# Summing the gate with one 32-bit matmul per tile in place of two 16-bit ones

## What was changed

The 16-bit tiles `gate_hi`, `gate_lo` and `tri` go. TensorE sums `gate` itself, in 32 bits, against the triangular matrix as it came in with the constants. VectorE loses 24 roundings, 2 subtractions and 3 copies of the matrix; GpSimd loses 22 subtractions. `gate` is now held until its sum is done. The rest of the order on every engine is as it was.

```diff
-        tri = ring("tri", 3, [P, P], F16)
-        tri_from = [CONST[:, CONST_AT[i]:CONST_AT[i + 1]] for i in (0, 2, 3)]
+        tri = [CONST[:, CONST_AT[i]:CONST_AT[i + 1]] for i in (0, 2, 3)]
-        gate_hi, gate_lo = (ring(k, 2, [P, TILES, P], F16) for k in ("gate_hi", "gate_lo"))
...
             def max_gate(kh):
                 dve.wait_ge(gln_ready, kh + 1)
                 if kh > 1:
-                    dve.wait_ge(gate_lo_ready, kh - 1)
+                    dve.wait_ge(c_done, kh - 1)
                 nc.vector.scalar_tensor_tensor(gate[kh % 2][:], pGV[:, 0], -1.0 / UW, gln[kh % 2][:],
                                                ALU.mult, ALU.max).then_inc(gate_ready, 1)
-
-            def split_gate_hi(kh):
-                dve.wait_ge(gate_ready, kh + 1)
-                if kh > 1:
-                    dve.wait_ge(c_done, kh - 1)
-                nc.vector.tensor_copy(gate_hi[kh % 2][:], gate[kh % 2][:]).then_inc(gate_hi_ready, 1)
...
             def sum_gate(kh, r_before):
                 n = (kh >= KH0) + (kh >= KH0 + NA)
-                pe.wait_ge(gate_lo_ready, kh + 1)
+                pe.wait_ge(gate_ready, kh + 1)
                 if kh > 0:
                     pe.wait_ge(ek_ready, kh)
                 if r_before > 0:
                     pe.wait_ge(r_raw_ready, r_before)
                 for j in range(TILES):
                     o = pC[:, j * P:(j + 1) * P]
-                    nc.tensor.matmul(o, gate_hi[kh % 2][:, j, :], tri[n][:], start=True, stop=False)
-                    last = nc.tensor.matmul(o, gate_lo[kh % 2][:, j, :], tri[n][:], start=False, stop=True)
+                    last = nc.tensor.matmul(o, gate[kh % 2][:, j, :], tri[n], start=True, stop=True)
                 last.then_inc(c_done, 1)
```

More of the change, by code:

```diff
@@ L200, in build @@
             ("wg_done", "head_done", "wraw_ready", "whi_ready", "w_ready", "gb_ready", "e_ready"))
-        tri_ready = [sem(f"tri_ready{n}") for n in range(3)]
         zeroed, q_zeroed, ones_ready = sem("zeroed"), sem("q_zeroed"), sem("ones_ready")
@@ L209, in build @@
         gcap_ready, gln_ready, gate_ready = sem("gcap_ready"), sem("gln_ready"), sem("gate_ready")
-        gate_hi_ready, gate_lo_ready, c_done = sem("gate_hi_ready"), sem("gate_lo_ready"), sem("c_done")
+        c_done = sem("c_done")
         eq_ready, ek_ready, q_done, k_done = sem("eq_ready"), sem("ek_ready"), sem("q_done"), sem("k_done")
@@ L375, in _ @@
             load_weights(1, pool)
-            def split_gate_lo(kh):
-                pool.wait_ge(gate_hi_ready, kh + 1)
-                if kh > 1:
-                    pool.wait_ge(c_done, kh - 1)
-                nc.gpsimd.tensor_tensor(gate_lo[kh % 2][:], gate[kh % 2][:], gate_hi[kh % 2][:],
-                                        ALU.subtract).then_inc(gate_lo_ready, 1)
             def gated_out(g):
@@ L391, in gated_out @@
                 nc.gpsimd.tensor_tensor(og[:, g % PG, :], o_r[g % 2][:], fac[:], ALU.mult).then_inc(og_ready, 1)
[L393 to L398, removed]
+            gated_out(0); gated_out(1); gated_out(2); gated_out(3); gated_out(4); gated_out(5); gated_out(6)
+            gated_out(8); gated_out(9); gated_out(10); gated_out(11); gated_out(12); gated_out(13); gated_out(14)
         @block.scalar
@@ L599, in weights_lo @@
                                                ALU.mult, ALU.subtract).then_inc(w_ready[n], 1)
-            def prepare_sums(n):
-                dve.wait_ge(const_in, DMA)
-                nc.vector.tensor_copy(tri[n][:], tri_from[n]).then_inc(tri_ready[n], 1)
             def prepare_head(n, bank):
@@ L788, in _ @@
                 nc.vector.memset(Qbd[m][:], 0.0).then_inc(q_zeroed, 1)
[L789 to L797, removed]
@@ L798, in _ @@
-            max_gate(8); split_gate_hi(7); cap_exp_r(1); out_r(1); decay_q(6); cap_gate(9); prepare_sums(2); factor_log(0)
-            decay_k(6); split_gate_hi(8); cap_exp_r(2); max_gate(9); mask_scores(2, 0); decay_q(7); split_gate_hi(9)
-            cap_gate(10); decay_k(7); decay_q(8); mask_scores(2, 1); max_gate(10); split_gate_hi(10); decay_k(8); out_r(2)
-            cap_gate(11); cap_exp_r(3); weights_hi(1); factor_log(1); decay_q(9); max_gate(11); mask_scores(3, 0)
-            split_gate_hi(11); mask_scores(3, 1); decay_k(9); cap_gate(12); decay_q(10); max_gate(12); split_gate_hi(12)
@@ L803, in _ @@
[L803 to L822, removed]
+            center(0); prepare_norm(0); center(1); copy_gate_weight(0, pC); weights_hi(0); weights_lo(0); norm_x(0)
@@ new lines, in _ @@
+            norm_x(1); split_lo(0); prepare_norm(1); copy_lo(0); center(2); split_lo(1); cap_gate(0); copy_lo(1)
+            max_gate(0); prepare_head(0, pHead[0]); copy_gate_weight(1, pO); prepare_head(1, pHead[1]); cap_gate(1)
+            norm_x(2); max_gate(1); center(3); decay_k(0); cap_gate(2); decay_q(0); max_gate(2); decay_k(1); decay_q(1)
+            cap_gate(3); split_lo(2); max_gate(3); decay_q(2); norm_x(3); cap_gate(4); decay_k(2); max_gate(4)
+            mask_scores(0, 0); cap_exp_r(0); cap_gate(5); decay_q(3); max_gate(5); mask_scores(0, 1); decay_k(3)
@@ new lines, in _ @@
+            cap_gate(6); split_lo(3); max_gate(6); decay_k(4); out_r(0); cap_gate(7); decay_q(4); mask_scores(1, 0)
+            max_gate(7); decay_q(5); mask_scores(1, 1); cap_gate(8); decay_k(5); max_gate(8); cap_exp_r(1); out_r(1)
+            decay_q(6); cap_gate(9); factor_log(0); decay_k(6); cap_exp_r(2); max_gate(9); mask_scores(2, 0)
+            decay_q(7); cap_gate(10); decay_k(7); decay_q(8); mask_scores(2, 1); max_gate(10); decay_k(8); out_r(2)
+            cap_gate(11); cap_exp_r(3); weights_hi(1); factor_log(1); decay_q(9); max_gate(11); mask_scores(3, 0)
@@ new lines, in _ @@
+            mask_scores(3, 1); decay_k(9); cap_gate(12); decay_q(10); max_gate(12); decay_k(10); out_r(3)
+            factor_log(2); cap_gate(13); decay_q(11); mask_scores(4, 0); max_gate(13); decay_k(11); cap_exp_r(4)
+            mask_scores(4, 1); cap_gate(14); decay_k(12); decay_q(12); factor_log(3); max_gate(14); out_r(4)
+            mask_scores(5, 0); mask_scores(5, 1); cap_gate(15); factor_log(4); decay_q(13); max_gate(15); out_r(5)
+            store(0); cap_exp_r(5); decay_q(14); decay_k(13); factor_log(5); cap_exp_r(6); center(4); decay_k(14)
@@ new lines, in _ @@
+            decay_q(15); mask_scores(6, 0); mask_scores(6, 1); weights_lo(1); cap_exp_r(7); decay_k(15); out_r(6)
+            norm_x(4); factor_log(6); split_lo(4); store(1); mask_scores(7, 0); center(5); store(2); center(6)
+            mask_scores(7, 1); out_r(7); cap_gate(16); last_silu(7); max_gate(16); norm_x(5); cap_gate(17); last_out(7)
+            max_gate(17); decay_q(16); store(3); decay_k(16); cap_gate(18); center(7); split_lo(5); norm_x(6)
+            max_gate(18); mask_scores(8, 0); split_lo(6); decay_q(17); cap_gate(19); decay_k(17); cap_exp_r(8)
@@ new lines, in _ @@
+            out_r(8); max_gate(19); norm_x(7); split_lo(7); decay_k(18); copy_lo(2); mask_scores(9, 0); decay_q(18)
+            cap_gate(20); factor_log(8); max_gate(20); cap_exp_r(9); out_r(9); decay_k(19); decay_q(19)
+            mask_scores(10, 0); cap_gate(21); factor_log(9); cap_exp_r(10); max_gate(21); decay_q(20); decay_k(20)
+            mask_scores(11, 0); out_r(10); cap_gate(22); mask_scores(12, 0); max_gate(22); decay_q(21); cap_exp_r(11)
+            decay_k(21); mask_scores(12, 1); factor_log(10); cap_exp_r(12); out_r(11); cap_gate(23); max_gate(23)
@@ L824, in _ @@
+            mask_scores(13, 0); factor_log(11); decay_q(22); decay_k(22); out_r(12); mask_scores(13, 1)
+            mask_scores(14, 0); cap_exp_r(13); decay_k(23); factor_log(12); out_r(13); decay_q(23); mask_scores(14, 1)
+            cap_exp_r(14); mask_scores(15, 0); store(4); factor_log(13); out_r(14); mask_scores(15, 1); cap_exp_r(15)
+            factor_log(14); store(5); out_r(15); last_silu(15); store(6); last_out(15); store(7); store(8)
         @block.tensor
@@ L1116, in _ @@
             project_k(0); var_x(2); project_q(0); keep_clock(3, pC); project_z(1)
-            pe.wait_ge(tri_ready[0], 1)
+            pe.wait_ge(const_in, DMA)
             sum_gate(0, 0)
@@ L1163, in _ @@
             keep_clock(1, pA[:, 1]); project_z(17); project_q(16); keep_clock(3, pA[:, 1])
-            pe.wait_ge(tri_ready[1], 1)
             pe.wait_ge(msln_ready, 8)
@@ L1174, in _ @@
             project_r(10, 20); project_q(19); mean_square(9); project_v(20); project_z(21)
-            pe.wait_ge(tri_ready[2], 1)
             sum_gate(20, 11); project_q(20); project_k(20); attend_early(10); scores_early(11); project_r(11, 21)
```

## What the kernel has to compute

```
q = x @ Wq * Dk ** (-0.5);  k = x @ Wk;  v = x @ Wv
gk = log_sigmoid(x @ Wg1 @ Wg2) / 32.0
gc = cumsum(gk, axis=2)                 # within a chunk of 32
q_i = q * exp(gc);  k_i = k * exp(-gc)
A = mask(einsum('ncthd,ncshd->nchts', q_i, k_i))
o = einsum('nchts,ncshd->ncthd', A, v) + (the part carried between chunks)
```

## Where the time went without the edit

| | before |
|---|---|
| time, median of 3 runs | 179.01 us (178.67 to 179.74) |
| profiled execution, slowest core | 180.0 us span |
| PE busy | 164.6 us (91%) |
| DVE busy | 147.9 us (82%) |
| ACT busy | 139.1 us (77%) |
| POOL busy | 46.7 us (26%) |
| chain that ended last | PE 56%, ACT 16%, issue 9%, DMA 7%, DVE 7%, POOL 1% |

### Its profile

How to read it: one execution, slowest core, us unless ns; L and a number is a source line. 1 busy time by engine, 2 the same in 40 slices (tenths; PEclk the granted TensorE clock), 3 DMA queues, 4 the chain that set the end, 5 groups by cost and what they waited for, 6 DMA issues and landing times.

```text
span 180.0 us, 7667 instructions; the slowest of 8 cores (175.2 to 180.0 us)
## 1 busy us (share of the span) xinstructions
PE 164.6 (91%) x3178; PEld 118.7 (66%) x3178; DVE 147.9 (82%) x259; ACT 139.1 (77%) x267; POOL 46.7 (26%) x46
## 2 busy tenths in 40 slices
PE   2979978999989999999999999999899989999992
PEld 1548766878767677787465778755656676765661
DVE  5662698999999998999898849978989787757962
ACT  2274599998987978896796768998898995867580
POOL 6000004050524542225522200221152053122230
PEclk9995899999999999999999999999999996999999
DMA  6833253103341424210202022101110200000101
GB/s 133 215 125 113 37 96 69 39 13 67 50 91 27 88 46 83 52 36 4 60 0 62 7 47 51 20 7 26 29 31 5 33 4 4 4 7 4 61 22 44
DMA packets 27427, 8.60 MB, mean 48 GB/s; under 512 B 24512, under 2 KB 25504, under 8 KB 27392
## 3 DMA queue, kind: packets, MB, share of 16 engines
q1 hardware_dynamic: 26800, 7.41, 20.0%
q10 hardware_dynamic: 416, 0.35, 0.9%
q0 software_dynamic: 176, 0.35, 0.8%
HBM read 2.63 MB, written 0.52 MB: 18 GB/s over the span
## 4 chain that ended last, share of the span: by engine, by line
PE 56%; ACT 16%; issue 9%; DMA 7%; DVE 7%; POOL 1%; SPq 1%; DVEq 0%; ACTq 0%; POOLq 0%
PE pAO L940 7%; DMA Whead<-in_head 5%; PE pAO L1044 4%; PE pAO L997 4%; PE pQK L892 4%; PE pAO L959 3%; PE pQK L893 3%; PE pC L923 3%; ACT v L449 2%; PE pC L840 2%; PE pGV L876 2%; PE pAO L1017 2%; PE pC L924 2%; DMA Qbd<-QI 2%; PE pGV L877 2%
## 5 line engine op out<-in xcount | busy, mean ns | idle before, releaser
L381 POOL TENSOR_TENSOR gate_lo<-gate,gate_hi 128x512 f16<-128x512 f32 x22 | 26.3, 1194 | 92.9 <-DVE gate_hi L664 92.9
L391 POOL TENSOR_TENSOR og<-o_r,fac 128x512 f32<-128x512 f32 x14 | 17.9, 1276 | 34.0 <-ACT fac L526 18.6
L439 ACT ACTIVATE gexp<-pGV 128x512 f32<-128x512 f32 x24 | 14.4, 598 | 6.6 <-PE pGV L877 6.3
L714 DVE TENSOR_TENSOR AT<-pAO,CONST 128x1024 f32<-128x1024 f32 x16 | 19.3, 1215 | 0.0
L657 DVE SCALAR_TENSOR_TENSOR gate<-pGV,gln 128x512 f32<-128x512 f32 x24 | 16.5, 687 | 2.5 <-ACT gln L459 1.9
L721 DVE TENSOR_TENSOR AT<-pAO,CONST 128x1024 f32<-128x1024 f32 x12 | 14.7, 1221 | 3.8 <-PE pAO L997 3.7
L459 ACT ACTIVATE gln<-gcap 128x512 f32<-128x512 f32 x24 | 15.2, 635 | 2.3 <-DVE gcap L650 2.1
L940 PE MATMUL pAO<-Qbd,ki 128*64 128x128 f32 x256 | 16.2, 276 | 0.6 <-DMA Qbd<-QI 0.6
L892 PE MATMUL pQK<-F,Whi 128*128 128x512 f16 (+1 forms) x48 | 16.5, 346 | 0.2
L893 PE MATMUL pQK<-F,Wlo 128*128 128x512 f16 (+1 forms) x48 | 16.4, 343 | 0.0
L940 PEld LDWEIGHTS pAO<-Qbd,ki 128*64 128x64 f32 x256 | 13.8, 137 | 2.2 <-DMA Qbd<-QI 0.8
(11 more groups left out here) (161 smaller groups left out, 423.9 us busy)
## 6 DMA issues: line engine op xcount, KB each, us to landing
Qbd<-QI SPq DMA_DIRECT2D x28, 64.0 KB, 2.0
X<-in_x SPq DMA_DIRECT2D x4, 260.0 KB, 6.7
F<-U0hi SPq DMA_DIRECT2D x14, 64.0 KB, 2.5
F<-U0lo SPq DMA_DIRECT2D x14, 64.0 KB, 2.6
XRES<-in_xres SPq DMA_DIRECT2D x1, 512.0 KB, 3.4
F<-U SPq DMA_DIRECT2D x16, 32.0 KB, 2.1
F<-UL SPq DMA_DIRECT2D x12, 32.0 KB, 2.1
CONST<-in_const SPq DMA_DIRECT2D x1, 336.0 KB, 8.6
```

The source lines that it names most:

```text
L381: nc.gpsimd.tensor_tensor(gate_lo[kh % 2][:], gate[kh % 2][:], gate_hi[kh % 2][:], ALU.subtract).then_inc(gate_lo_ready, 1)
L391: nc.gpsimd.tensor_tensor(og[:, g % PG, :], o_r[g % 2][:], fac[:], ALU.mult).then_inc(og_ready, 1)
L714: nc.vector.tensor_tensor(to[:].rearrange("p (a w q) -> p a w q", w=2, q=OWN), pA[:, x, :].rearrange("p (a q) -> p a q", q=OWN).unsqueeze( ...
```

## A guess before measuring

The prediction took TensorE to set the pace for long stretches. Added costs of 4.0, 1.3 and 2.7 us, less 2.5 us given back, left 5.5 us more: 184.5 us, between 181 and 188.5.

## Measured

New time over old: 1.047, so slower.

The changed kernel takes 188.27 us (median of 4 runs, 187.16 to 189.13), the kernel before 179.38 us in the same comparison (4 runs, 178.67 to 180.79). The ratio is 1.047, with a 95% interval of 1.0393 to 1.0547: slower, by 7 to 10 us. In the profiled execution the slowest core spans 187.2 us, where it was 180.0 us; the median of the eight cores is 183.5 us, where it was 177.9 us. Neither difference is the change's steady cost. And the profiled execution of the kernel before was a long one: in 13 later executions of that kernel the median core spans 174.5 to 176.1 us.

What follows compares the result with a forecast made beforehand.

Steps and rivals of the forecast that it cites:

- TensorE sets the pace from about 62 to 97 us, and nine longer sums come through in full there, 4.0 us: On TensorE between 62 and 97 us, about nine longer sums were to cost their full added time, 4.0 us.
- The price of a 32-bit sum, read from the spare matmuls: On TensorE, four 32-bit calls at 0.22 us each were to take 0.89 us per sum, where the old took 0.44 us.
- 10.8 us in all, of which 2.7 us are absorbed in waits: On TensorE, 24 sums were to add 0.45 us each; of twelve sums' 5.4 us about half vanishes in waits.
- its two TensorE stretches: Where TensorE paces: 62 to 97 us, nine sums, 4.0 us in full, and a late stretch, three sums, 1.3 us.
- 2.5 us given back by a freer VectorE and an earlier first sum: Removed VectorE work and an earlier first sum were to return some 2.5 us, estimated from 0.68 us subtractions and few waits.
- The sum: Whole kernel: the added costs less the return were to leave 5.5 us more, 184.5 us.
- The other side, 177 us, with VectorE as the true limit: VectorE, 82% busy, limits; some 10 us of roundings return, about 177 us; chance of faster by over 0.5%: 0.06.

## Looking back

### Why the prediction was right, and where its terms were off

The main cause of the measured outcome is TensorE's time for the sum. A 32-bit matmul of 128 columns takes 0.22 us where a 16-bit one takes 0.055 us, four times as long, and it replaces two. A sum behind a projection takes 0.89 us in place of 0.44 us (74.27 to 75.16 us in the changed kernel), and the 24 sums of core 0, each up to the start of the next matmul, take 23.2 us in place of 12.2 us, on an engine whose work follows piece on piece for most of the kernel.

With the 32-bit sum put in alone, the split kept, the kernel took 188.64 us against 179.67 us; with the split taken out alone, the sum left in 16 bits, 179.4 us; with the 16-bit matmuls merely doubled, 188.92 us, but with 2.0 to 3.5 us in which TensorE stood still for no recorded reason behind 100 us, where the kernel with the 32-bit sum put in alone had 0.6 us at most.

Layer one, where no core had a lowered clock, is the clean comparison: 67.4 us before, 72.6 us with the whole change, 72.7 us with the 32-bit sum alone, 71.5 us with the 16-bit matmuls doubled, and 67.1 us with the split taken out alone.

- **TensorE sets the pace from about 62 to 97 us, and nine longer sums come through in full there, 4.0 us.** The pace was right, the count was not. The chain there runs along TensorE, before and after, but only seven sums fall between 62 and 97 us on the core that was read. From the sum of piece 10, at about 61 us, to the last score of layer one, six sums brought 2.3 us of the 2.7 us that they can. The stretch in which TensorE sets the pace is longer than the forecast had it: from the first score, at about 30 us, to that sum, seven sums brought 3.0 us of 3.1 us. Over both, the kernel grew from 67.4 to 72.6 us.
- **The price of a 32-bit sum, read from the spare matmuls.** Right: 0.89 us was forecast, and the chain shows eight records in 0.89 us where a projection stands ahead of the sum. Over the 13 sums of layer one on core 0, each up to the start of the next matmul, the addition is 0.48 us for each and not 0.45 us (12.8 against 6.5 us). The reading hung on one detail: four calls stand in the code as one `keep_clock(4)`, and the trace has eight records for them. Whoever takes a record for a call reads 0.11 us for a 32-bit matmul, finds it equal to two 16-bit ones, and forecasts a free change and 10 us of VectorE's time won. The Trainium skill, page "FP8 and Floating Point Precision", section "TensorE Precision Notes", states that a true 32-bit matmul takes four passes through the array; the trace agrees, with 0.22 us against 0.055 us.
- **10.8 us in all, of which 2.7 us are absorbed in waits.** The size holds, the place was partly wrong. The 32-bit sum alone cost 4.9% of 179.67 us, 8.9 us (7.4 to 10.3), so about 1.9 us of the 10.8 us were absorbed (0.5 to 3.4 us). The forecast had half of the added time absorbed outside its two TensorE stretches, before 62 us too. There it mostly wasn't: the seven sums between 30 and 61 us lost only 0.1 us of 3.1 us. Of the three ahead of the first score, 1.3 us, 0.5 us came through with the 32-bit sum put in alone (30.8 against 30.3 us on the cores at full clock). In the first part of layer two, where ScalarE is on much of the chain, seven sums brought 1.5 to 2.6 us of 3.1 us by the cores at full clock.
- **2.5 us given back by a freer VectorE and an earlier first sum.** This is the term that missed. It measured 0.3 us with the split taken out alone (0.7 us slower to 1.3 us faster). The first sum did come earlier there, at 19.2 us against 20.2 us on the cores at full clock, but the first score only from 30.3 to 30.1 us. The busy time did fall, by 9.7 us on VectorE and 26.1 us on GpSimd, but it turned into idle time: VectorE waited 7.0 us for ScalarE's exponentials of the gate after the change, 3.2 us before, to name the largest part.
- **The sum.** 10.8 less 1.9 less 0.3 is 8.6 us, and the change measured 8.4 us by the ratio and 8.9 us by the medians (7 to 10). The forecast of 5.5 us, 184.5 us, was on the right side and too small, by 2.2 us for the return that didn't come and by up to 0.8 us for the absorption. That the time of 188.27 us lies inside the range of 181 to 188.5 us is partly luck: two of its four runs, 188.98 and 189.13 us, lie outside.
- **The other side, 177 us, with VectorE as the true limit.** It fell: with 9.6 us less work on VectorE and TensorE's work unchanged, the kernel took 179.4 us against 179.67 us.

The slower weight load of the 32-bit form can matter little. Its records are 0.192 us long where the 16-bit ones are 0.098 us, but they overlap the matmuls. In layer one, doubling the 16-bit matmuls cost 4.1 us and the 32-bit sum 5.3 us, so at most 1.2 us there belong to the 32-bit form, and whether the weight load makes them isn't shown. The Trainium skill, page "TensorE: Matmul & The Clock Gate", section "Weight-path perf modes — Fast Weight Load (FWL) and DoubleRow", states that the fast load is on for full 128-column weights unless they are 32-bit; the two durations agree with that, and don't show it by themselves.

### What to carry to other kernels

Work taken off busy engines can be worth next to nothing while another engine sets the pace, and most of what is added to that engine comes through (8.9 of 10.8 us here): price a change first on the engine that the chain names. Before a 32-bit matmul takes the place of a pair of 16-bit ones, find the same shape in the trace and count calls in the code against records in the trace. To tell engine time from everything else that an edit brings, double the old instructions in place and leave all the rest alone; then compare stretch by stretch and not only the totals, as the added instructions can bring stops of their own. Before a stretch of one profiled execution is set against another's, look at the granted clock over it on every core.

### What the runs showed of the hardware

TensorE sometimes stops in the middle of a run of small matmuls, waiting for nothing that the profile records. The chain of the changed kernel's slowest core near its end (start us, us, what):

```profile
169.16 0.34 PE pAO L998 x11
169.50 1.98 issue
171.47 1.71 PE pAO L998 x53
173.19 1.91 PE pAO L960 x64
175.10 0.54 PE pC L856
175.64 0.43 PE pC L857
176.06 1.72 PE pQK L1007 x2
```

After eleven of 64 matmuls the engine stood still for 1.98 us, and after that its work goes at about half pace: two matmuls of 512 columns on `osq` take 1.72 us, where the same pair takes 0.91 us at 75 us. The granted clock was 1.00 up to 171 us, so for nearly all of the hole, and 0.50 from 172 to 177 us: the lower of its two levels, 1.2 GHz against 2.4 GHz. On this core the late attention takes 22.4 us from first to last, on the other seven 17.6 or 17.7 us. So 4.7 us of this core's 187.2 us span are this hole and the clock after it. The kernel before has a hole of 0.47 us at 148.24 us on its slowest core, at full clock, and from 150 to 152 us the granted clock is 0.50 there.

A hole alone doesn't bring the clock down. Before the change all eight cores stop in that run of matmuls, for 0.2 to 0.7 us; from 140 to 160 us the granted clock was 0.91 or 0.83 on seven of them and 1.00 on the eighth, core 5, whose hole was one of the longest, 0.74 us. With the 16-bit matmuls of the sum doubled, core 4 had holes of 0.77, 1.15, 0.20 and 0.79 us behind 139 us and a granted clock of 1.00 throughout.

Nor do the holes fall just anywhere. They stand after the same matmul on most or all cores of one execution, and at other places in another kernel. Before the change it is behind 26 recorded matmuls of a run of 64 late scores, on all eight cores, at 143 to 148 us. With the 16-bit matmuls of the sum doubled, two of the places are in the middle of the last sum and after eleven of 64 matmuls of late scores, there for 0.8 or 1.1 us on all eight cores. An edit of TensorE's order can so add or take away a microsecond that has nothing to do with what the edit was for. What makes the holes stays open. They and the falls of the clock are why the cost is read from many runs and from stretches at full clock, and not from one slowest core's span.
